# Key projection of the feed-forward layers in three passes of rounded parts, and a new order in the third tile

### What does this kernel compute?

```python
x = x + 0.5 * ffn(layernorm(x))
x = x + attention(layernorm(x))       # rms norm, 16 heads of 64, window of 32, a sigmoid gate per head
x = x + 0.5 * ffn(layernorm(x))

def ffn(x):                           # the same weights both times
    x_prev = x shifted by one token
    xr = mu_r * x + (1 - mu_r) * x_prev
    xk = mu_k * x + (1 - mu_k) * x_prev
    r = sigmoid(xr @ W_r.T)
    k = xk @ W_k.T                    # the key projection
    return r * (square(relu(k)) @ W_v.T)
```

### Which lines change?

The key projection's input xk is split by GpSimd into a rounded part xk_hi (float32r) and the rest xk_lo, and the weights once, by VectorE, into wk_hi and wk_lo; the projection is then three float32r matmuls in place of one in float32. The first layer's projection (k1) moves behind the products of the fourth tile and its receptance projection (r1) ahead of them, with ScalarE's relu and tanh moved likewise. In the third tile the transpose of y (T1) moves ahead of the products; ScalarE evicts it earlier, too. VectorE's product with tanh_r for the second layer (gated) moves from the start of the third tile to the second tile, ahead of the rest of the statistics. GpSimd's difference for the second layer moves to the start of the slot.

```diff
-        (2, "F"), (2, "out"), (2, "zT"), (2, "G"), (2, "T1"),
-        (3, "F"), (3, "out"), (3, "T2"), (3, "k1"), (3, "r1")]
+        (2, "F"), (2, "out"), (2, "zT"), (2, "T1"), (2, "G"),
+        (3, "F"), (3, "out"), (3, "T2"), (3, "r1"), (3, "k1")]
...
TensorE
+            pe.wait_ge(s_wksplit, 1)
...
                 def ffn_k(q, kind, layer, gg):
-                    pe.wait_ge(s_mix[layer], gg + 1)
+                    pe.wait_ge(s_xksplit[layer], gg + 1)
                     take(WORK_BANK[q, kind])
-                    mm(work(q, kind), ffn_wT[:, 1, :], xk[layer][:, :], start=True, stop=True).then_inc(s_kp[layer], 1)
+                    mm(work(q, kind), wk_lo[:, :], xk_hi[layer][:, :], start=True, stop=False)
+                    mm(work(q, kind), wk_hi[:, :], xk_lo[layer][:, :], start=False, stop=False)
+                    mm(work(q, kind), wk_hi[:, :], xk_hi[layer][:, :], start=False, stop=True).then_inc(s_kp[layer], 1)
...
                 def ffn_r(q, kind, layer, gg):
+                    pe.wait_ge(s_mix[layer], gg + 1)
                     by_tile(q, kind, xr[layer], ffn_wT[:, 0, :], s_rp[layer])
...
+                    if q == 2 and not late and group(s + 3):
+                        turn(2, "T1", y[0], s_yTp[0], g + 4, s_y[0], s_yT[0])
                     if q == 2 and late and group(s + 2):
                         gates(2)
-                    if q == 2 and late and group(s + 3):
-                        turn(2, "T1", y[0], s_yTp[0], g + 4, s_y[0], s_yT[0])
...
                     if q == 3 and not late and group(s + 3):
+                        ffn_r(3, "r1", 0, g + 3)
+                    if q == 3 and late and group(s + 3):
                         ffn_k(3, "k1", 0, g + 3)
-                    if q == 3 and late and group(s + 3):
-                        ffn_r(3, "r1", 0, g + 3)
...
ScalarE
+                    if q == 2 and group(s + 3):
+                        turned(2, "T1", 0, g + 3)
...
                     if q == 3 and group(s + 3):
-                        relu(3, "k1", 0, g + 3)
+                        tanh(3, "r1", 0, g + 3, s == -3)
...
-                    if q == 2 and group(s + 3):
-                        turned(2, "T1", 0, g + 3)
...
                     if q == 3 and group(s + 3):
-                        tanh(3, "r1", 0, g + 3, s == -3)
+                        relu(3, "k1", 0, g + 3)
...
VectorE
+                    dve.wait_ge(s_trc, 1)
+                    together(link(dve.tensor_copy(wk_hi[:, :], ffn_wT[:, 1, :])))
+                    dve.tensor_tensor(wk_lo[:, :], ffn_wT[:, 1, :], wk_hi[:, :].bitcast(f32), ALU.subtract
+                                      ).then_inc(s_wksplit, 1)
                     scale_weights()
...
-                    if q == 2 and group(s - 2):
-                        gated(1, "v2", 1, g - 2)
                     if scored(s, q):
                         together(maxima(q))
...
                         for _ in sums(q):
                             next(beside, None)
+                    if q == 1 and group(s - 2):
+                        gated(1, "v2", 1, g - 2)
                     together(beside)
...
GpSimd
+                def split(layer, gg):
+                    pool.wait_ge(s_mix[layer], gg + 1)
+                    links[0] += 1
+                    pool.tensor_copy(xk_hi[layer][:, :], xk[layer][:, :]).then_inc(s_poollink, 1)
+                    pool.wait_ge(s_poollink, links[0])
+                    pool.tensor_tensor(xk_lo[layer][:, :], xk[layer][:, :], xk_hi[layer][:, :].bitcast(f32),
+                                       ALU.subtract).then_inc(s_xksplit[layer], 1)
...
+                if group(s - 2):
+                    difference(1, g - 2)
                 if group(s + 2):
                     square(0, g + 2)
                 if group(s - 2):
-                    difference(1, g - 2)
+                    split(1, g - 2)
                 if group(s + 2):
                     add(0, g + 2)
...
                 if group(s + 3):
                     difference(0, g + 3)
+                    split(0, g + 3)
```

More of the change, by code:

```diff
@@ L117, in macaron @@
         xk = [sb(f"xk{i}", [128, GROUP]) for i in range(2)]
+        xk_hi = [sb(f"xk_hi{i}", [128, GROUP], f32r) for i in range(2)]
+        xk_lo = [sb(f"xk_lo{i}", [128, GROUP], f32r) for i in range(2)]
+        wk_hi = sb("wk_hi", [128, 128], f32r)
+        wk_lo = sb("wk_lo", [128, 128], f32r)
         kact = [sb(f"kact{i}", [128, GROUP]) for i in range(2)]
@@ L146, in macaron @@
         s_gp, s_g, s_gexp, s_stat = (sem(n) for n in ("s_gp", "s_g", "s_gexp", "s_stat"))
-        s_y, s_yTp, s_yT, s_diff, s_mix, s_kp, s_relu, s_kact, s_rp, s_th, s_vp, s_gv, s_x = (
+        s_y, s_yTp, s_yT, s_diff, s_mix, s_xksplit, s_kp, s_relu, s_kact, s_rp, s_th, s_vp, s_gv, s_x = (
             [sem(f"{n}{i + 1}") for i in range(2)]
-            for n in ("s_y", "s_yTp", "s_yT", "s_diff", "s_mix", "s_kp", "s_relu", "s_kact", "s_rp", "s_th", "s_vp",
+            for n in ("s_y", "s_yTp", "s_yT", "s_diff", "s_mix", "s_xksplit", "s_kp", "s_relu", "s_kact", "s_rp", "s_th", "s_vp",
                       "s_gv", "s_x"))
-        s_link, s_store = sem("s_link"), sem("s_store")
+        s_link, s_poollink, s_store, s_wksplit = (sem(n) for n in ("s_link", "s_poollink", "s_store", "s_wksplit"))
         def group(s):
@@ L754, in _ @@
             pool.wait_ge(s_const, 16)
+            links = [0]
             def slot(g, s):
```

### What did one profiled run look like?

One profiled execution on the slowest core, in us unless ns is written; L12 is line 12 of the kernel. 1 busy time (PEld: TensorE's weight loads), 2 busy tenths in 40 slices (PEclk: granted clock), 3 DMA queues, 4 the chain that ended last, 5 costly groups with the idle time before them and its releaser, 6 DMA issues.

```text
span 906.2 us, 17098 instructions
## 1 busy us (share of the span) xinstructions
PE 834.1 (92%) x6557; PEld 597.0 (66%) x6557; DVE 723.9 (80%) x2056; ACT 614.5 (68%) x1183; POOL 112.0 (12%) x100
## 2 busy tenths in 40 slices
PE   3577999999999999999999999999999999999974
PEld 2554666677667766777667766776677666766563
DVE  3336888898889888888889889888888888887963
ACT  2464767868686777868687777867677677767542
POOL 1010000111211111111201111111201111101012
PEclk9788999999999999999999999999999999999988
DMA  9100000000000000000000000000000000000000
GB/s 265 39 24 22 1 24 2 22 2 13 24 13 23 13 24 1 18 19 14 23 13 23 13 24 1 13 24 13 23 14 23 13 24 1 13 23 13 1 13 24
DMA packets 18738, 20.29 MB, mean 22 GB/s; under 512 B 1888, under 2 KB 13024, under 8 KB 18528
## 3 DMA queue, kind: packets, MB, share of 16 engines
q1 hardware_dynamic: 17936, 19.17, 6.7%
q10 hardware_dynamic: 720, 0.02, 0.0%
HBM read 6.86 MB, written 4.19 MB: 12 GB/s over the span
## 4 chain that ended last, share of the span: by engine, by line
PE 55%; DVE 30%; ACT 11%; issue 2%; DMA 1%; POOL 1%; SPq 0%; POOLq 0%; DVEq 0%
PE ps L404 13%; PE ps L353 10%; PE ps L380 5%; DVE P L708 4%; ACT t L503 4%; ACT P_hi L495 4%; PE ps L291 4%; DVE m_half L645 4%; PE ps L363 3%; PE ps L365 3%; PE ps L364 3%; PE ps L284 3%; DVE shift_rows L654 3%; DVE d_half L664 2%; PE ps L386 2%
## 5 line engine op out<-in xcount | busy, mean ns | idle before, releaser
L404 PE MATMUL ps<-fold_vo,U 128*128 128x128 f32 x2048 | 243.9, 278 | 8.8 <-DVE tanh_r L691 6.6
L404 PEld LDWEIGHTS ps<-fold_vo,U 128*128 128x128 f32 x2048 | 240.3, 194 | 16.0 <-issue 10.2
L495 ACT ACTIVATE P_hi<-P 128x1024 f16<-128x1024 f32 x64 | 67.7, 1058 | 181.8 <-DVE P L708 181.8
L503 ACT ACTIVATE t<-ps 128x512 f32<-128x512 f32 x256 | 143.7, 603 | 10.3 <-PE ps L365 3.1
L523 ACT ACTIVATE U<-ps 128x512 f32<-128x512 f32 x256 | 131.7, 603 | 17.1 <-PE ps L386 17.1
L645 DVE TRANSPOSE_TENSOR_REDUCE m_half<-ps 128x16 f32<-128x512 f32 x128 | 89.6, 710 | 53.4 <-PE ps L353 46.7
L353 PE MATMUL ps<-t,zT 128*32 128x512 f32 x1024 | 123.9, 602 | 1.4 <-ACT ps L516 1.4
L719 DVE TENSOR_TENSOR P_lo<-P,P_hi 128x1024 f16<-128x1024 f32 x64 | 78.1, 1220 | 39.7 <-ACT P_hi L495 39.7
L363 PE MATMUL ps<-zT_hi,fold_qk_lo 128*128 128x512 f32 x256 | 101.8, 398 | 0.0
L365 PE MATMUL ps<-zT_hi,fold_qk_hi 128*128 128x512 f32 x256 | 101.3, 396 | 0.0
L364 PE MATMUL ps<-zT_lo,fold_qk_hi 128*128 128x512 f32 x256 | 100.8, 394 | 0.0
(11 more groups left out here) (90 smaller groups left out, 1206.0 us busy)
## 6 DMA issues: line engine op xcount, KB each, us to landing
z_own<-z_parts SPq DMA_DIRECT2D x16, 256.0 KB, 2.4
out_dram<-x SPq DMA_DIRECT2D x16, 256.0 KB, 2.3
z_prev<-z_parts SPq DMA_DIRECT2D x16, 192.0 KB, 2.5
t<-in_L_attn_W_qkv_dram SPq DMA_DIRECT2D x1, 1536.0 KB, 8.5
z_prev<-z_parts SPq DMA_DIRECT2D x16, 48.0 KB, 2.1
x<-in_L_attn_x_dram SPq DMA_DIRECT2D x2, 256.0 KB, 6.2
t<-in_L_attn_W_out_dram SPq DMA_DIRECT2D x1, 512.0 KB, 10.2
cst<-in_constants_dram SPq DMA_DIRECT2D x1, 344.0 KB, 5.1
```

Source lines behind the costliest of these rows:

```text
L404: op = mm(work(q, "out")[:, 0:128], U[:, h, :, :].rearrange("p b q -> p (b q)"), fold_vo[:, h, :], start=(h == 0), stop=(h == HEADS - 1))
L495: act.activation(P_hi[:, :, :], P[q % 2][:, :, :], ACT.Copy).then_inc(s_phi, 1)
L503: act.activation(t[(s + ahead) % 2][:, h, :], prod(j), ACT.Copy).then_inc(s_tev, 1)
```

### How fast was the old version?

| | |
|---|---|
| time, median of 3 runs | 909.53 us (908.06 to 909.89) |
| profiled execution, time and span | 908.0 us, 906.2 us |
| TensorE (PE) matmuls busy | 834.1 us (92%) |
| VectorE (DVE) busy | 723.9 us (80%) |
| ScalarE (ACT) busy | 614.5 us (68%) |
| GpSimd (POOL) busy | 112.0 us (12%), 100 instructions |
| GpSimd difference, 128x512, mean | 1207 ns (32 of them) |
| GpSimd addition to x, 128x512, mean | 1275 ns (32 of them) |
| granted TensorE clock, mean | 0.978 |
| chain that ended last | PE 55%, DVE 30%, ACT 11%, POOL 1% |

### What did the forecast say?

TensorE's work and its two waits per group set the time. Projections (0.5 us) and the transpose of y (0.6 us) save 1.1 us a group, about 16.5 us over some 15 full groups: 893 us, range 885 to 902.

### What happened to the run time?

Run time went up by 2.4%.

The changed kernel takes 930.66 us (median of 6 runs, 929.5 to 931.92) beside 909.43 us of the kernel before: a ratio of 1.0235 with a 95% interval of 1.0222 to 1.0248, so 21 us slower.

A forecast was written before the change was run, and what follows sets the result against it.

The forecast's parts named there:

- The failed step: Third tile: moving the tanh_r product removes TensorE's 0.45 us wait; the 0.37 us wait for t keeps the products' start.
- The end of the run: First and last groups: their projections overlap idle time and give little; no size was given.
- The three passes: TensorE's key projection: three rounded passes take 0.69 us against 0.95, giving back 0.26 us each, 0.5 us a group.
- The step of 0.23 us: TensorE's key projection: one pass of rounded parts costs one step, 483.02 less 482.79 or 0.23 us.
- The price of the split: Four more GpSimd operations a group, about 1.2 us each; P_lo perhaps 1 us late in two tiles; few microseconds lost.
- the transpose of y in TensorE's wait: Third tile: the transpose of y is done while TensorE waits ahead of the products, gaining 0.6 us a group.
- strongest way to a slower time: GpSimd and VectorE block each other over 1 us in both tiles; TensorE waits 1.5 us a group; 916 us; slower 0.06.
- the 15 groups of the forecast: Middle of the run: some 15 groups of four tiles run full, each gaining 1.1 us, about 16.5 us together.

The follow-up runs named there:

- the new order alone: Kernel before with T1 ahead of the third tile's products, k1 and r1 exchanged, GpSimd's difference first in the slot; no split, product unmoved: 902.40 us, ratio 0.9916.

### Why was the prediction wrong?

The main cause of the 21 us is one move: VectorE's product with tanh_r ahead of the rest of the layer norm's statistics. It lets GpSimd start an addition beside small VectorE instructions that take both inputs from SBUF, and one of them then stands still until the addition is through. Put alone into the kernel before, the move gives 931.67 us, and put back in the changed kernel it gives 909.93 us in place of 930.66.

- **The failed step: that moving the product only takes TensorE's wait for it away, and that VectorE's maxima and P (the softmax's weights), ScalarE's rounded part P_hi and its evictions of t (the product for the next scores), all behind it, "don't start earlier", so that the third tile's products start where they did.** They start later. The product releases GpSimd's addition of tanh_r to x. Before, that addition ran beside VectorE's maxima, which read PSUM. Now it starts inside the statistics, and one of their small products takes 1.26 in place of 0.17 us. VectorE has no idle time from there to P, so the rows that carry the maxima to TensorE (shift_rows), P, P_hi and the evictions of t all come about 1.1 us later. TensorE, which had no wait for shift_rows in the middle of the run, now waits 0.77 us for them. With the addition alone held back until the statistics were done, that wait was gone, the kernel took 913.84 us in place of 930.66 and a group 51.35 in place of 52.43 us: the time at which GpSimd starts makes this, and neither the amount of work nor the end of the statistics (nbias) coming behind the product. Of the move by itself the prediction was right: with the addition held back TensorE's wait for tanh_r was replaced by 0.84 us for t, and a group took 51.35 us beside 51.33 with the product put back, so nothing was gained. That GpSimd and VectorE hold each other up was foreseen, for the four added operations; that the change also moves an old GpSimd operation was not seen.
- **The end of the run, of which the prediction said only that the projections there "overlap idle time and give little".** Behind the last products the path grew from 28.0 to 36.7 us. In the last slots nothing hides the order: VectorE waits there for another group's value projection before it may begin the last statistics, which start 5.15 in place of 0.33 us behind their input. With the move and without the split the end took 32.7 us, with the split and without the move 31.5 us. In the changed kernel 1.6 us of it are the last output matmuls, which ran 5.48 in place of 3.85 us at a granted clock of 0.69. These come neither from the split nor from the move: with the split and without the move they ran 5.47 us, with the move alone in the old order 5.47 us, too, but with the move in the new order and no split, and with the whole change and only the addition held back, 3.84 us; and the kernel before ran two earlier sets as slowly, 5.44 and 5.36 us. Why the clock falls is open.
- **The three passes, 0.26 us saved in each projection.** In the new order a projection took 1.05 us from its start to the next instruction as float32 and takes 0.89 or 0.90 us in three passes, so 0.16 us are saved, about 0.3 us a group in place of 0.5. The step of 0.23 us was read in the middle of a run of equal passes; here the first pass, behind the products of P with z, takes 0.33 us to the second, and the last 0.33 us to the scores behind it.
- **The price of the split, "at most a few microseconds".** It is 7.5 us, by the kernels without the moved product: 902.40 us with the new order alone, 909.93 us with the split and its passes added. GpSimd's subtraction for xk_lo holds up VectorE's subtraction for P_lo, the rest of P (1.85 in place of 1.22 us); with VectorE so much later, GpSimd's square of the keys falls on m_full, a step of the maxima (1.03 in place of 0.17 us), and TensorE waits 0.55 us for t ahead of the second tile's products. With the subtraction held back until P_lo was done, besides the addition, that wait was gone and a group took 50.76 us. Without the moved product the split makes a group 0.54 us longer in spite of the shorter projection, and the end 3.5 us, 1.6 of them by the place of the slow output matmuls.
- **Right: the transpose of y in TensorE's wait.** It was put at 0.6 us a group. The new order alone measured 0.50 us a group, and 902.40 us, 7.0 us under the kernel before; the stretch behind the third tile's products, which the transpose left, is 0.47 us shorter (12.79 in place of 13.26), and the one ahead of them, which it entered, is as long as before (13.16 and 13.14). The wait for the product with tanh_r, 0.47 us a group, stays in that kernel.

The prediction's strongest way to a slower time, GpSimd and VectorE holding each other up by more than 1 us, named the right conflict, in other operations, and was given too small a chance. Its figure was 916 us, the measured one is 930.66. The figure does not follow from its own words either: 1.5 us a group beyond the gain, over the 15 groups of the forecast, would be about 932 us.

### What carries over to other kernels?

When an instruction is moved on one engine, look at what it releases on the others and beside what that will now run: here the engine at work 12% of the time decided. A VectorE chain of small instructions with two SBUF inputs is a bad neighbour for a GpSimd operation of 1 us, since the one that meets it is held up for the rest of it (0.17 to 1.26 us here). Beside VectorE's reads of PSUM the same addition cost nothing: the two reductions of the maxima kept their 1.30 us. Look at the last slots by themselves: an order that is free in the steady stretch can put another group's chain in front of the end.

### What did the runs show of the hardware?

A VectorE instruction with both inputs in SBUF is held for the rest of GpSimd's instruction, though its own is small: 0.17 us became 1.26 us. It goes the other way, too. In the fourth tile GpSimd's cast to xk_hi, 0.61 us when VectorE isn't in its way, takes 1.54 us beside P_lo; VectorE's P_lo ends at 487.26, the cast at 487.73:

```profile
486.04 1.22 DVE L730 TENSOR_TENSOR P_lo<-P,P_hi 128x1024 f16<-128x1024 f32 x1
```

```profile
486.19 1.54 POOL L779 CAST xk_hi<-xk 128x512 fp32r<-128x512 f32 x1 [7.15 <-DVE xk L695]
```

A float32r pass over 512 columns steps at 0.23 us behind another of its kind. Behind the products of P with z (32*128 in the timeline) and ahead of the scores (128*32) the step was 0.33 us, so three passes ran 0.89 us there, where two float32 halves took 0.95 to 1.06 us. Ahead of a 128*128 matmul the last pass stepped at 0.23 us, too: at the end of the kernel with the split and without the moved product it starts at 887.25 and the receptance projection behind it at 887.48.
